# Masks and an index row in PSUM instead of SBUF, in the first layer's scatter stage of a graph network

### What does this kernel compute?

```python
def _seg_softmax(e, idx, num_segments):
    m = jax.ops.segment_max(e, idx, num_segments=num_segments)
    ex = jnp.exp(e - m[idx])
    s = jax.ops.segment_sum(ex, idx, num_segments=num_segments)
    return ex / s[idx]

e = attn_src[src] + attn_dst[dst] + attn_edge        # 8 heads
e = leaky(e)
a_dst = jnp.clip(_seg_softmax(e, dst, N_NODES), 1e-09)
a_src = jnp.clip(_seg_softmax(e, src, N_NODES), 1e-09)
a = jnp.sqrt(a_dst * a_src)
```

### Which lines change?

ScalarE copies the first NT = 25 numbers of `iota_row` into a PSUM bank at the start of the stage, and the compare that makes `hhi` reads them there. After the lookup, when the banks are free, ScalarE copies the four masks of the destination order (128x416 each) into four banks, and the long scans and the products of the softmax by destination read them there. The short mask rows (`fmT`, `fnegT`, `gmT`) stay where they are, and so does the softmax by source in the next stage.

```diff
+class OrderInBanks:
+    def __init__(self, o, banks):
+        self.fm, self.fneg, self.last, self.gm = (bank[:, 0:ET] for bank in banks)
+        self.fmT, self.fnegT, self.gmT = o.fmT, o.fnegT, o.gmT
...
+    banks_free, masks_in = sem("sc_banks_free"), sem("sc_masks_in")
+    order = OrderInBanks(g.od, g.ps[0:4])
+    iota, iota_in = g.ps[2][:, 0:NT], sem("sc_iota_in")
...
             @block.scalar
             def _(e):
+                e.activation(iota, g.iota_row[:, 0:NT], ACT.Copy).then_inc(iota_in, 1)
                 with e.Fori(0, RI) as k:
...
+                e.wait_ge(banks_free, 1)
+                for bank, mask in zip((order.fneg, order.last, order.gm, order.fm),
+                                      (g.od.fneg, g.od.last, g.od.gm, g.od.fm)):
+                    e.activation(bank, mask[:, :], ACT.Copy).then_inc(masks_in, 1)
                 e.wait_ge(exp_asked, 1)
...
-                    e.tensor_tensor(hhi[:, s, :, :], bc_mid(g.iota_row[:, 0:NT], RU), bc_last(g.shi_c[:, at], NT),
-                                    ALU.is_equal)
+                    e.tensor_tensor(hhi[:, s, :, :], bc_mid(iota, RU), bc_last(g.shi_c[:, at], NT), ALU.is_equal)
...
+                e.wait_ge(iota_in, 1)
                 prepare(0, 0)
...
                 e.wait_ge(look.masked[1], 2 * look.turns + 1)
+                e.sem_inc(banks_free, 1)
...
                 link(e.tensor_copy(S[:, :, :], E[:, :, :]))
-                seg_softmax(e, g, link, flip, exp, 8, g.od, S, T1, T2, carry)
+                e.wait_ge(masks_in, 4)
+                seg_softmax(e, g, link, flip, exp, 8, order, S, T1, T2, carry)
```

### What did one profiled run look like?

The page is one execution under the profiler, slowest core; times in us unless marked ns, Lnnn a source line. Parts: engine busy times, 40 slices in busy tenths (PEclk is TensorE's granted clock), DMA queues, the critical chain, the costliest instruction groups (busy, mean ns, idle before and its releaser), DMA issues. The chain is left out here.

```text
span 3719.7 us, 53116 instructions
## 1 busy us (share of the span) xinstructions
PE 2032.2 (55%) x13772; PEld 1686.9 (45%) x13772; DVE 2559.8 (69%) x6806; ACT 936.6 (25%) x2409; POOL 2183.0 (59%) x2149
## 2 busy tenths in 40 slices
PE   5220566650003622842557556555556588888886
PEld 4210566540003520532456554555555456666655
DVE  2973888999486964597556446545546688888886
ACT  2100001000000000100546441000001367777764
POOL 0777577778406764047577764777771555555562
PEclk7555555785556765855778777777778799999997
DMA  3000233220102312044344433433331778888871
GB/s 129 8 7 22 93 100 99 66 49 3 53 19 46 66 25 62 8 157 142 78 106 106 105 91 111 140 104 105 104 104 36 232 244 247 246 244 247 242 235 36
DMA packets 294701, 401.41 MB, mean 108 GB/s; under 512 B 121381, under 2 KB 217997, under 8 KB 293005
## 3 DMA queue, kind: packets, MB, share of 16 engines
q1 hardware_dynamic: 201208, 215.32, 18.8%
q0 software_dynamic: 87456, 170.60, 17.7%
q10 hardware_dynamic: 5861, 13.54, 1.0%
HBM read 369.23 MB, written 35.15 MB: 109 GB/s over the span
## 5 line engine op out<-in xcount | busy, mean ns | idle before, releaser
L1610 DVE TENSOR_TENSOR acc<-acc,ps 128x256 f32 x832 | 351.0, 422 | 416.8 <-PE ps L1654 406.3
L1872 POOL DMA_INDIRECT G<-XLD,src_t_sb x400 | 379.6, 949 | 289.4 <-PE ps L2182 195.6
L748 POOL DMA_INDIRECT RECD<-REC,rank_c x416 | 458.2, 1101 | 149.4 <-issue 126.5
L1517 POOL DMA_INDIRECT a_G<-H2D,src_t_sb x416 | 403.8, 971 | 187.0 <-issue 126.5
L1654 PE MATMUL ps<-a_OH,a_G 128*128 128x128 f32 x1664 | 298.8, 363 | 211.1 <-DMA a_G<-H2D,src_t_sb 204.4
L1654 PEld LDWEIGHTS ps<-a_OH,a_G 128*128 128x128 f32 x1664 | 289.3, 275 | 220.7 <-issue 211.8
L1517 POOL DMA_INDIRECT ring<-WHD,dsts_t x320 | 304.1, 950 | 123.3 <-issue 94.2
L1654 PE MATMUL ps<-HT,ring 128*128 128x128 f32 x1408 | 243.4, 349 | 208.6 <-ACT ring L1554 200.8
L1654 PEld LDWEIGHTS ps<-HT,ring 128*128 128x128 f32 x1408 | 231.9, 258 | 220.0 <-issue 132.0
L1554 ACT ACTIVATE ring<-ring,a_W 128x128 f32<-128x128 f32 x704 | 209.6, 387 | 249.4 <-DMA ring<-WHD,dsts_t 173.4
L846 PE MATMUL ps<-win_d,X 128*128 128x25 f32 x832 | 187.5, 389 | 139.3 <-DVE X L798 139.3
(11 more groups left out here) (437 smaller groups left out, 4805.6 us busy)
## 6 DMA issues: line engine op xcount, KB each, us to landing
f_XR<-XRD SPq DMA_DIRECT2D x416, 192.0 KB
f_rowb<-LRD SPq DMA_DIRECT2D x104, 256.0 KB, 4.2
sc_lka_picked<-in_src_row_dram SPq DMA_DIRECT2D x26, 512.0 KB
X<-in_src_row_dram SPq DMA_DIRECT2D x26, 512.0 KB
HT<-DLOW SPq DMA_DIRECT2D x26, 512.0 KB
sc_lka_row<-SLOW SPq DMA_DIRECT2D x34, 256.0 KB
lk_row<-SLOW SPq DMA_DIRECT2D x30, 256.0 KB
RECD<-REC,rank_c POOLq DMA_INDIRECT x416
```

Source lines behind the costliest of these rows:

```text
L748: e.indirect_dma_start(out=g.RECD[:, :], out_offset=IOA(ap=g.rank_c[:, j:j + 1], axis=0), in_=REC[:, j, :], in_offset=None).then_inc(lande ...
L1517: e.indirect_dma_start(out=G[:, s, i, :], out_offset=None, in_=table, in_offset=IOA(ap=index[:, t:t + 1], axis=0))\
L1610: e.tensor_tensor(w, w, g.ps[i % BANKS][:, 0:D].rearrange("p (h n) -> p h n", h=2), ALU.add).then_inc(added, 1)
L1872: e.indirect_dma_start(out=G[:, t % RING, :], out_offset=None, in_=g.XLD[:, :], in_offset=IOA(ap=g.src_t[:, t:t + 1], axis=0))\
```

### What were the times without the change?

| what | before |
|---|---|
| median of 3 runs | 3720.03 us |
| profiled execution, its time | 3721.54 us |
| its span in the profile | 3719.7 us |
| VectorE (DVE) busy | 2559.8 us (69%) |
| GpSimd (POOL) busy | 2183.0 us (59%) |
| TensorE (PE) busy | 2032.2 us (55%) |
| ScalarE (ACT) busy | 936.6 us (25%) |
| indirect DMA issues to `RECD` (L748) | 416, 458.2 us busy, 1101 ns mean |

### What happened to the run time?

The kernel now needs 0.63% less time.

The changed kernel takes 3696.54 us (median of 4 runs, 3694.63 to 3697.41) against 3719.17 us before in the same comparison (4 runs). The ratio is 0.9937, 95% interval [0.9919, 0.9954], so 17 to 30 us are gained; the medians are 22.6 us apart. The profiled execution took 3697.41 us, its span is 3695.3 us, 24.4 us shorter than before.

The account below looks back on a forecast made before the run. The prediction took the scatter stage to be bound by GpSimd's indirect DMA issues, lengthened by VectorE instructions with two SBUF sources. About 18 us from scans and 6.9 us from masked products made 25 us, giving 3695 us, between 3687 and 3708 us.

Parts of the forecast that it names:

- Who ends the stage: Scatter stage: GpSimd's last indirect DMA issue ends it, about 30 us behind VectorE, and still does near 954 us after the change.
- The scans: 64 long scans: with one PSUM source, three to four issues per pass lose 0.57 to 0.69 us each, about 18 us.
- The masked products: Two of the four long products: with one PSUM source they give back 3.44 us each, 6.9 us together.
- The sum: Scatter stage: scans' 18 us and masked products' 6.9 us together give 25 us.
- the two products without a mask: Softmax products that the change leaves alone: they keep their stalls.
- the gain is passed on behind the barrier: Next stage: it begins after the barrier, so the gain reaches the kernel's end.
- The index row: The one-hot's short compares, reading the index row from PSUM: they bring 0 to 5 us.
- VectorE's durations and the copies: VectorE's durations stay as they are; ScalarE's bank copies take about 2 us against 12 us before the masks are read.
- The feared slower kernel: Scans reading PSUM masks take twice as long, VectorE ends near 1009 us, kernel takes 3750 us; chance of slower 0.03.
- The mechanism: VectorE and GpSimd share access to SBUF, held by an instruction with two SBUF sources; issues then take 1.53 to 4.40 us.

### Why was the prediction right?

**Main cause.** In the stretch where the change acts the kernel is bound by GpSimd's 416 indirect DMA issues. Before the change an issue was lengthened when it started under a scan or a product of VectorE with both sources in SBUF. One source in PSUM ends that: the issues' busy time fell from 458.2 to 433.1 us and their whole span from 584.7 to 559.5 us, 25.2 us, with VectorE's durations unchanged. With the masks copied by the same ScalarE instructions to another place in SBUF instead, the kernel took 3721.92 us, ratio 0.9991 [0.9982, 1.0001], and the span of the issues was 584.7 us again. So the bank, and not the copy or the new address, is the cause.

**Who ends the stage.** The prediction said that GpSimd ends last, 30 us behind VectorE, and that it would still be last at about 954 us. That held: GpSimd ended at 954.74 us, VectorE's last product at 950.11 us. By these two ends, shorter issues can still give 4.6 us at most (an estimate); behind that VectorE ends last.

**The scans.** The issues beside them were forecast to give back 18 us. With only the scans' masks in PSUM the kernel took 3706.17 us, ratio 0.9948 [0.9931, 0.9965], and the issues' span was 19.5 us shorter. The term itself is right: beyond 0.96 us each, the issues that start beside scans lose 17.9 us in sum before and nothing in this kernel. Most of the rest, 2.2 us, comes from the four products, which still hold an issue each but catch it later.

**The masked products.** They were put at 3.44 us each, 6.9 us together. With their mask alone in PSUM the span was 8.1 us shorter, the kernel took 3718.57 us and the ratio was 0.9986 [0.9976, 0.9996]. In the kernel that has the scans' masks in PSUM already, the products' mask there too brought 565.2 - 559.5 = 5.7 us (with the index row, which gave nothing alone). The two parts are not quite additive, because what a product costs depends on when the issue starts. Before the change it started 0.06 us into the product and took 4.40 us; with the scans out of the way it starts 0.72 us into the product and takes 3.73 us.

**The sum.** 25 us was forecast, 25.2 us is what the issues' span lost. That the two agree to 0.2 us is in part luck. The two terms alone come to 24.7 us in the traces; the two products without a mask hold their issues for 0.4 us less, and the issues ahead of the softmax differ by amounts of this size from kernel to kernel (beyond 0.96 us each, those up to 690 us lose 20.5 us before and 21.1 us after). The stage began 1.1 us later in the profiled execution, and the spans differ by 24.4 us, the medians by 22.6 us. The next stage's first VectorE work on the records came at 976.51 us instead of 1000.61 us, so the gain is passed on behind the barrier.

**The index row.** The forecast allowed 0 to 5 us. With the index row alone in PSUM the kernel took 3724.19 us against 3723.15 us, ratio 1.0003 [0.9992, 1.0013]. The reason is where the issues start, and not that the compare is short: in the loop that works out the ranks, no issue of the kernel before starts under this compare of 0.36 us. The one issue in eight that takes 1.46 us starts under the next instruction of VectorE, ends 0.83 us behind it, and takes as long with the index row in PSUM.

**VectorE's durations and the copies.** Both stayed out of the way, as forecast. Eight scans take 7.42 us with the mask in PSUM (7.44 before), a masked product 3.62 us as before. The four copies on ScalarE run from 829.86 to 831.69 us, and the first scan that reads a bank starts at 842.51 us. The feared slower kernel, with scans twice as long from PSUM, did not come about.

**The mechanism.** The traces show that scans and products of VectorE hold an issue when both sources lie in SBUF, and that one source in PSUM frees it. Two SBUF sources are not the only thing that holds an issue, as the last section shows. The Trainium skill's page "SBUF — State Buffer", section "Who interferes with whom", has this as a rule: a VectorE instruction with two SBUF inputs contends with a GpSimd instruction that reads SBUF, over a port pair that they share. By that rule the trace agrees: an issue that started under such a product of the softmax took 3.68 to 4.40 us instead of 0.96 us, in the kernels before and after. The same section tells of a probe in which `tensor_tensor` did not stall DMA; here it did stall the issue of one, by these numbers. That an indirect DMA issue counts as such a reader, through the column of row numbers that it fetches, is our reading and was not tried by itself.

### What carries over to other kernels?

Where GpSimd issues the indirect DMAs that end a stage, look at the durations of those issues beside VectorE's timeline: what an issue takes beyond the shortest one (0.96 us here) is time that VectorE's instructions cost, even when VectorE itself has slack. A mask that is read many times is a good operand to move to a free PSUM bank, since four copies of about 0.5 us on ScalarE bought 25 us here. Before moving an operand, look whether issues start under the instruction that reads it, and how much of it is then left: scans, which start every 0.93 us, and products of 3.62 us paid, and a compare of 0.36 us under which no issue of its loop started did not.

### What did the runs show of the hardware that was not expected?

A held issue ends at a fixed distance behind the product that holds it. In the changed kernel the product of 880.56 us ends at 884.18 us and the issue at 885.02 us; that of 946.49 us ends at 950.11 us and the issue at 950.94 us. With only the scans' masks in PSUM it was 864.12 and 864.95 us, with the masks elsewhere in SBUF 862.65 and 863.49 us: 0.83 or 0.84 us each time. Behind a scan the distance is a little shorter: before the change one of 845.14 us ends at 846.14 us, and the issue of 845.38 us at 846.91 us. So an issue that starts under a product costs, beyond its 0.96 us, what is left of the product at that moment less 0.12 us. By the same sum, an estimate, an issue that starts under a compare of 0.36 us loses 0.24 us at most; the one that did so in the lookup lost 0.10 us.

An issue that has begun a little earlier is not held. This is the kernel with the masks elsewhere in SBUF, at a product with two SBUF sources ahead of the softmax:

```profile
832.30 0.96 POOL L760 DMA_INDIRECT RECD<-REC,rank_c  x1 [0.30 <-issue]
832.41 3.62 DVE L850 TENSOR_TENSOR X<-X,REC 128x3328 f32<-128x3328 f32 x1
833.56 3.30 POOL L760 DMA_INDIRECT RECD<-REC,rank_c  x1 [0.30 <-issue]
```

The first issue started 0.11 us ahead of the product and took 0.96 us; the next one was held. The access that such a product blocks therefore seems to lie in the first 0.11 us of an issue.

Two SBUF tensors are not needed. In the rank loop of the kernel before, 50 issues start under L798, which compares one tensor in SBUF (128x1024, int32 to f32) with one number for each partition. All of them end 0.82 to 0.85 us behind its end, and they make up 13.5 of the 20.5 us that the issues up to 690 us lose. The change leaves this as it was. The same operation on bf16 tensors in the lookup held none of the 16 issues that started under it (0.96 us each). What sets the two apart no run tried.

A copy within SBUF seems to block a later part of an issue as well, which no run tried by itself. This is the stretch ahead of the softmax in the changed kernel:

```profile
836.93 3.62 DVE L852 SCALAR_TENSOR_TENSOR X<-X 128x3328 f32<-128x3328 f32 x1
838.03 4.57 POOL L759 DMA_INDIRECT RECD<-REC,rank_c  x1 [0.30 <-issue]
840.59 1.90 DVE L853 COPY U<-X 128x3328 f32<-128x3328 f32 x1
```

The two-source instruction (both sources are the same tensor) ends at 840.55 us, so by the distance above the issue should have ended at 841.39 us. It ended at 842.60 us, 0.11 us behind the end of the copy at 842.49 us. The reciprocal of 20.95 us, which has one source too, held none of the issues beside it (0.96 us each).
